# Linear attention's norm as large operations, and depthwise filters by taps over the whole image

### What does this kernel compute?

```python
# layer 0: deformable attention; the depthwise 3x3 filter gives q, k, v
qkv = x @ w_qkv + b_qkv
qkv = conv2d(qkv.transpose(0, 3, 1, 2), w_dw, padding=1, groups=3 * c) + b_dw[None, :, None, None]
...
k_list.append(deform_sample(kv[0, :, i], off, mask, dil, dil * PAD))
...
# layer 1: linear attention; its output is normalised over the channels
q = softmax(q, axis=-1) * (1.0 / np.sqrt(DIM_HEAD))
k = softmax(k, axis=1)
context = einsum('bnhd,bnhe->bhde', k, v / n)
out = einsum('bhde,bnhd->bnhe', context, q)
out = einsum('bhwd,dc->bhwc', out.reshape(b, h, w, DIM), w_out) + b_out
mu = mean(out, axis=-1, keepdims=True)
var = mean(square(out - mu), axis=-1, keepdims=True)
out = (out - mu) * rsqrt(var + LN_EPS) * ln_scale
```

### What does the change do?

The mixing matrix of the output projection has its row mean taken away, so that each output token comes out of the matmul with mean zero. ScalarE, which evicts each bank of outputs, also writes its squares. VectorE then gets the variance from one reduction over the squares, and multiplies with the scale and the root in operations over 128x4096. The filters of batches 1 to 3 use the whole-image form that batch 0 had: one operation of 128x4096 for each tap, accumulated in SBUF. The transposes of v move from slot 37 to slot 36, and `points` has 37 slots.

```diff
--- before.py
+++ after.py
@@ -195,8 +195,7 @@
         blocks = st.sb("blocks", [P, P])
         late = area[:, 7 * N:AREA]
         mix = late[:, 8 * NT:8 * NT + C]
-        lst = late[:, 12 * NT:18 * NT].rearrange("p (t k) -> p t k", k=6)
-        lmv = late[:, 18 * NT:20 * NT].rearrange("p (t k) -> p t k", k=2)
+        mmean = late[:, 12 * NT:12 * NT + 1]
         lve, lrt, lsc = (late[:, (20 + i) * NT:(21 + i) * NT] for i in range(3))
 
         NB = 4
@@ -327,7 +326,7 @@
             return begun(t + 1)
 
 
-        PG, LG = 38, 47
+        PG, LG = 37, 47
         alone = [("qkv", (f, g), 5 + i) for i, f in enumerate((1, 2, 0)) for g in range(NG)] + [("vf", g, 9) for g in range(NG)]
         alone += [(kind, 0, 17) for kind in ("qt", "offc", "offs")]
         alone += [("qt", g, 19) for g in range(1, NG)] + [("offc", g, 20) for g in range(1, NG)] + [("offs", g, 28) for g in range(1, NG)]
@@ -796,6 +795,8 @@
                                 act.wait_ge(a_rec, stored(min(BATCH - 1, b + 2)))
                                 act.wait_ge(l_out, b * 32)
                             ins = act.activation(k_t[:, 4 * g:4 * g + 4, :].rearrange("p t d -> p (t d)"), bank, ACT.Copy)
+                        if kind == "o":
+                            ins = act.activation(fin[:, 4 * g:4 * g + 4, :].rearrange("p t d -> p (t d)"), bank, ACT.Square)
                         ins.then_inc(l_act, 1)
                     yield
 
@@ -882,14 +883,6 @@
                         step_a(dve.tensor_scalar(to, win, wd_s[:, f, 0:1], bd_s[:, f:f + 1], ALU.mult, ALU.add))
                     else:
                         step_a(dve.scalar_tensor_tensor(to, win, wd_s[:, f, t:t + 1], to, ALU.mult, ALU.add))
-
-            def filtered(f, g, dst):
-
-                acc = ps_c[:, :].rearrange("p (a b) -> p a b", b=W)
-                to = dst[:, g * 512:g * 512 + 512].rearrange("p (a b) -> p a b", b=W)
-                step_a(dve.tensor_scalar(acc, window(f, g, 0), wd_s[:, f, 0:1], bd_s[:, f:f + 1], ALU.mult, ALU.add))
-                for t in range(1, TAPS):
-                    step_a(dve.scalar_tensor_tensor(acc if t < TAPS - 1 else to, window(f, g, t), wd_s[:, f, t:t + 1], acc, ALU.mult, ALU.add))
 
             def points(b):
                 pj = plan(b)
@@ -994,21 +987,19 @@
                         filtered_whole(0, q_img, BOTTOM, 3, TAPS)
                         step_a(margin(Y, H))
                         dve.sem_inc(a_dw, 3)
-                    for f, slots in ((0, (8, 9, 9, 10, 10, 11, 11, 12)), (1, range(14, 22)), (2, (26, 27, 28, 29, 30, 32, 34, 35))):
-                        for g in range(NG):
-                            if b == 0 or slots[g] != slot:
+                    for f, slots in ((0, (9, 9, 10, 10, 11, 11, 12, 12, 12)), (1, (14, 15, 16, 17, 18, 19, 20, 21, 21)),
+                                     (2, (26, 27, 28, 29, 30, 31, 32, 34, 35))):
+                        for t in range(TAPS):
+                            if b == 0 or slots[t] != slot:
                                 continue
-                            if f == 0:
-                                dve.wait_ge(a_act, acted(b) + min(NG, g + 2))
-                            elif g == 0:
-                                dve.wait_ge(a_act, acted(b) + (3 * NG if f == 1 else PA))
-                            filtered(f, g, img[f])
-                            if g == NG - 1:
+                            if t == 0:
+                                dve.wait_ge(a_act, acted(b) + (NG, 3 * NG, PA)[f])
+                            filtered_whole(f, img[f], t0=t, t1=t + 1)
+                            if t == TAPS - 1:
                                 finished(f)
                     if slot == 36 and b:
                         dve.wait_ge(a_mst, b * 32 + 32)
                         blocks_of(1)
-                    if slot == 37 and b:
                         blocks_of(2)
                     if 26 <= slot < 30:
                         for g in range(2 * (slot - 26), 2 * (slot - 25)):
@@ -1068,26 +1059,22 @@
                         dve.wait_ge(l_rest_in, b * 80 + 80)
                         dve.wait_ge(a_rec, stored(min(BATCH - 1, b + 2)))
                         step_l(dve.tensor_scalar(mix, ps_c[:, P:2 * P], ksum[:, :], 1.0 / N, ALU.mult, ALU.mult))
-                        dve.scalar_tensor_tensor(mix, bl_s, float(HC) ** 0.5 / 4, mix, ALU.mult, ALU.add).then_inc(l_mixc, 1)
+                        step_l(dve.scalar_tensor_tensor(mix, bl_s, float(HC) ** 0.5 / 4, mix, ALU.mult, ALU.add))
+                        step_l(dve.tensor_reduce(mmean, mix, AX, ALU.add))
+                        step_l(dve.tensor_scalar(mmean, mmean, 1.0 / C, None, ALU.mult))
+                        dve.tensor_scalar(mix, mix, mmean, None, ALU.subtract).then_inc(l_mixc, 1)
                     if slot == 44:
                         dve.wait_ge(l_act, b * LJ + LJ)
-                        for t in range(NT):
-                            ins = dve.bn_stats(lst[:, t, :], k_t[:, t, :])
-                        step_l(ins)
+                        step_l(dve.tensor_reduce(lve, fin, AX, ALU.add))
+                        step_l(dve.tensor_scalar(lve, lve, 1.0 / C, 1e-5, ALU.mult, ALU.add))
+                        dve.sem_inc(l_lvar, 1)
                     if slot == 45:
-                        for t in range(NT):
-                            ins = dve.bn_aggr(lmv[:, t, :], lst[:, t, :])
-                        step_l(ins)
-                        step_l(dve.tensor_scalar(lve, lmv[:, :, 1], 1e-5, None, ALU.add))
-                        dve.sem_inc(l_lvar, 1)
                         step_l(dve.tensor_copy(ls_p, ls_s))
+                        step_l(dve.tensor_tensor(k_t, k_t, ls_p.unsqueeze(1).broadcast_to([P, NT, C]), ALU.mult))
                     if slot == 46:
                         dve.wait_ge(l_lstd, b + 1)
                         inverse_root(dve, step_l, lrt, lve, lsc)
-                        for t in range(NT):
-                            ins = dve.tensor_scalar(fin[:, t, :], k_t[:, t, :], lmv[:, t, 0:1], lrt[:, t:t + 1], ALU.subtract, ALU.mult)
-                        step_l(ins)
-                        step_l(dve.tensor_tensor(fin, fin, ls_p.unsqueeze(1).broadcast_to([P, NT, C]), ALU.mult))
+                        step_l(dve.tensor_tensor(fin, k_t, lrt.unsqueeze(2).broadcast_to([P, NT, C]), ALU.mult))
                         step_l(dve.tensor_tensor(fin, fin, l_tok, ALU.add))
                         dve.sem_inc(l_fin, 1)
                     yield
```

### What does the profiler show before the change?

One profiled execution on the slowest core, in us unless ns is written; L12 is line 12 of the kernel. 1 busy time (PEld: TensorE's weight loads), 2 busy tenths in 40 slices (PEclk: granted clock), 3 DMA queues, 4 the chain that ended last, 5 costly groups with the idle time before them and its releaser, 6 DMA issues. The chain is left out here.

```text
span 9502.7 us, 106096 instructions
## 1 busy us (share of the span) xinstructions
PE 2874.7 (30%) x40912; PEld 2125.1 (22%) x40912; DVE 5708.3 (60%) x6645; ACT 1461.5 (15%) x3352; POOL 5076.7 (53%) x4907
## 2 busy tenths in 40 slices
PE   5011011100100001100100001000255576999997
PEld 2000000000100000000000001000133465888885
DVE  4786858685455468585554555545473664555553
ACT  1000000000000001000100000000122232444442
POOL 3577777777777767777777757777000420000000
PEclk8555555555555555555555555555678787999998
DMA  4443454346333344346333343333223343222224
GB/s 103 104 113 106 114 146 107 109 113 155 101 101 101 100 115 111 109 114 156 100 101 101 101 113 107 101 101 99 45 37 143 99 106 96 63 66 65 68 65 181
DMA packets 892967, 982.35 MB, mean 103 GB/s; under 512 B 356116, under 2 KB 715144, under 8 KB 887432
## 3 DMA queue, kind: packets, MB, share of 16 engines
q0 software_dynamic: 224032, 612.67, 21.9%
q1 hardware_dynamic: 565768, 319.94, 13.8%
q10 hardware_dynamic: 102752, 43.68, 1.7%
HBM read 805.47 MB, written 164.01 MB: 102 GB/s over the span
## 5 line engine op out<-in xcount | busy, mean ns | idle before, releaser
L547 POOL DMA_INDIRECT l_rec<-records,l_row x4608 | 4853.7, 1053 | 1784.5 <-issue 1509.8
L1126 DVE TENSOR_TENSOR l_rec<-l_rec,l_psv 128x4608 f32<-128x4608 f32 x128 | 634.0, 4954 | 1855.6 <-DMA l_rec<-records,l_row 1794.8
L698 PE MATMUL l_pso<-l_wo,l_att_c 128*128 128x128 f32 x256 | 101.7, 501 | 4947.9 <-issue 3743.8
L698 PEld LDWEIGHTS l_pso<-l_wo,l_att_c 128*128 128x128 f32 x256 | 64.0, 311 | 5012.7 <-issue 3788.7
L1144 DVE TENSOR_REDUCE l_att_t<-l_rec 128x128 f32<-128x4608 f32 x128 | 1004.7, 7849 | 4.4
L2433 DVE COPY l3p_mix<-l3p_ps 128x512 f32<-128x512 f32 x1024 | 659.5, 686 | 572.7 <-PE l3p_ps L2309 572.7
L810 ACT ACTIVATE l_prob<-l_score,l_low 128x9 f32<-128x9 f32 x512 | 148.0, 291 | 4457.1 <-DVE l_psv L1127 1415.6
L2395 ACT ACTIVATE l3p_mix<-l3p_ps 128x512 f32<-128x512 f32 x1024 | 556.8, 596 | 659.9 <-PE l3p_ps L2309 659.9
L2270 POOL COPY l3p_four<-l3p_fil 128x128 f32 (+1 forms) x64 | 18.6, 291 | 1194.1 <-PE l3p_psm L2362 1193.9
L1142 DVE TENSOR_TENSOR l_rec<-l_rec,l_psv 128x4608 f32<-128x4608 f32 x128 | 634.0, 4953 | 13.8 <-DVE l_psv L1140 4.3
L1127 DVE TENSOR_REDUCE l_psv<-l_rec 128x144 f32<-128x4608 f32 x128 | 635.0, 4961 | 4.4
(11 more groups left out here) (354 smaller groups left out, 5564.0 us busy)
## 6 DMA issues: line engine op xcount, KB each, us to landing
l_rec<-records,l_row POOLq DMA_INDIRECT x4608
l2b_w<-l_w SPq DMA_DIRECT2D x32, 1024.0 KB, 11.0
records<-l_area SPq DMA_DIRECT2D x48, 512.0 KB
l_row<-meta SPq DMA_DIRECT2D x124, 154.0 KB
l_x_hat<-l3a_xout ACTq DMA_DIRECT2D x32, 512.0 KB, 4.8
l3p_xin<-l_x_hat SPq DMA_DIRECT2D x128, 128.0 KB, 3.1
l_y_raw<-l3p_yr SPq DMA_DIRECT2D x64, 256.0 KB, 3.2
l3p_yin<-l_y_raw SPq DMA_DIRECT2D x128, 128.0 KB, 2.9
```

Source lines behind the costliest of these rows:

```text
L547: pool.indirect_dma_start(out=rec[:, r, c % HT, :], out_offset=None, in_=records[b].rearrange("r c d -> r (c d)"), in_offset=bass.Indirect ...
L698: pe.matmul(ps_p, att_c[:, :], wo0_s[:, :], start=True, stop=True).then_inc(s_proj, 1)
L1126: step(dve.tensor_tensor(keys, keys, asked.broadcast_to([P, GROUPS, TAPS * CORNERS, HC]), ALU.mult))
```

### How fast was the old version?

| | us |
|---|---|
| median of 3 runs | 9500.77 (9499.86 to 9504.25) |
| profiled execution: time, span | 9504.49, 9502.7 |
| VectorE busy in the span | 5708.3 (60%) |
| GpSimd busy in the span | 5076.7 (53%) |
| L547 indirect gathers on GpSimd, 4608 operations | 4853.7 busy, 1509.8 idle by issue |
| L1126 first operation of a tile on VectorE, 128 | 634.0 busy, 1855.6 idle before it, 1794.8 of it for the gather |
| L892 filter taps into PSUM, 504 operations of 128x512 | 381.0 busy, 756 ns each |
| L884 filter taps over 4096 elements (batch 0), 8 operations | 4485 ns each |

### What was predicted before the run?

The prediction took GpSimd's gathers, not VectorE, to set the pace while tiles run. It summed 9501 - 28 (standstills) - 26 (last tile) - 17 (stretch to linear 3's load) - 4 (linear 3's norm) = 9426 us, range 9406 to 9458.

### Did it help?

The kernel now needs 0.75% less time.

The changed kernel takes 9430.26 us (median of 8, 9422.53 to 9441.9) against 9503.11 us, a ratio of 0.9925 with a 95% interval of 0.9914 to 0.9936: 0.75% faster. The profiled execution has a span of 9430.7 us, 72.0 us less than before. VectorE fell from 5708.3 to 5519.7 us of busy time, while GpSimd rose from 5076.7 to 5192.0.

The account below looks back on a forecast made before the run.

Parts of the forecast that it names:

- GpSimd sets the pace of the tiles: While tiles run, GpSimd's gathers and not VectorE set the pace: 1.40 us each, 50.3 us for a tile's 36.
- The standstills of GpSimd at the norm of linear 0 and 1 go: At the norm ending linear 0 and 1, two large operations replace 64 small ones and GpSimd's waits go: -28 us.
- The filters are slack: VectorE's filters lie where gathers set the pace, so making them cheaper (some 55 against 40 us) counts as 0.
- the rival that the prediction priced at 80 us: Long SBUF-to-SBUF taps slow GpSimd's gathers: 5% on roughly 1,600 us costs 80 us, about 9506 us; no separate chance given.
- The last tile follows the last gather at once: At the end of the tiles, without linear 2's statistics ahead, the last tile starts at about 6666, not 6692.06: -26 us.
- From the last tile to the load of linear 3: Without linear 2's scaling and store, this stretch takes an estimated 37 us in place of 54.2: -17 us.
- Linear 3's own norm: In linear 3's norm VectorE saves about 8 us and ScalarE's squares give back 4: -4 us.

### Why the time came out as predicted, and where the sum was off

The prediction was 9426 us within 9406 to 9458; the changed kernel takes 9430.3 us against 9503.1, a ratio of 0.9925 (0.9914 to 0.9936). The main cause is the one it named. The old norm of linear attention has 64 small VectorE operations for the statistics, and while GpSimd issues gathers at its steady pace most of them come out one in 1.40 us; they held VectorE for 72.6 us at the end of linear 0 (the linear attention of batch 0), where the large operations take 9.5. Adding 64 one-element memsets to the changed kernel cost 65.5 us of its gain (9495.8 us). The new norm with the old filters and 37 slots took 9415.8 us, better than the whole change, and the old norm with the old filters and 37 slots 9490.4; the spans of these two traces, which differ in the norm alone, are 71.4 us apart: the last tile starts 2.8 us after the last gather instead of 53.9 (51.1 us), the last gather starts 12.8 us earlier, and the rest falls in linear 3 and behind it.

Point by point, by the traces, whose spans differ by 72.0 us:

- GpSimd sets the pace of the tiles. Right for most of them: VectorE's busy time fell by 188.6 us and its waits for gathers grew by 478.7. It was wrong as far as it meant that VectorE can't slow GpSimd (see the filters).
- The standstills of GpSimd at the norm of linear 0 and 1 go, worth 28 us at the last gather. Right in kind: with the new norm and the old filters the last gather started at 6633.9 instead of 6663.2 us, 29.3 us earlier. But 16.4 of these the 37 slots bring with the old norm too, where the prediction counted on the slots at the last tile only. In the whole change it came at 6650.4, only 12.8 us earlier.
- The filters are slack, counted as 0. This step failed. A tap over the whole image takes 4.5 us with both inputs in SBUF, and a gather issued meanwhile takes mostly 4.0 to 4.2 us in place of 0.95 to 1.10; 78 gathers take over 3.5 us, 72 of them beside a tap. The last gather came 16.4 us later than with the filters in PSUM, and the kernel took 14.5 us more. With the old norm and 37 slots, the new filters made it slower than the kernel before (1.0020, 1.0011 to 1.0030), and the last gather 30.2 us later than with the old filters. The argument read "VectorE busy for 187.64 of 200 us and still 143 gathers" as proof that VectorE can't slow GpSimd, but in that stretch the filters wrote into PSUM in pieces of 0.76 us. This was the mechanism of the rival that the prediction priced at 80 us; it is real, at a fifth of that.
- The last tile follows the last gather at once, 26 us. Right: the lag fell from 28.85 to 2.70 us, 26.2 less.
- From the last tile to the load of linear 3, 17 us less. Right: 54.18 to 35.83 us, 18.4 less. Putting the slots back to 38 in the changed kernel lengthened this stretch by 10 us.
- Not forecast: the load of linear 3 no longer runs behind the store of linear 2, and its first statistics start 13.2 us after its issue in place of 20.6, 7.4 less.
- Linear 3's own norm, 4 us. Measured 7.3: from the first statistics to the final store 107.5 us became 100.2. ScalarE's squares take 0.59 to 0.77 us each, and each starts about 0.5 us after the copy before it, which is still running.

The sum 12.8 + 26.2 + 18.4 + 7.4 + 7.3 = 72.1 us is the difference of the traces, up to rounding. That the forecast of 75 came so near is in part luck, since two errors nearly cancel: the filters' 16.4 us not taken off, and 10.7 us of the tail not put in.

How much of the gain is the norm's and how much that of the three slots (`points`, a slot shorter now, runs three times ahead of linear 2's end) has no single answer. With 37 slots alone the kernel before gained 24.8 us (ratio 0.9977; 17.1 by the spans of the traces); putting 38 back cost the changed kernel 26 us, of which 17.5 are traced. Not all of that is the mere position behind the last tile: with the old norm the 37 slots also nearly halved a standstill, 53.06 to 29.75 us.

Why a hold of 273 us on the gathers costs 16 is shown in part. After a hold or a standstill GpSimd takes 44.7 to 44.8 us for a tile's 36 gathers, for one to five tiles, and then about 50.1 again. In the changed kernel a tile under taps took up to 61 us and the tiles right behind 44.8. What it is that allows the faster pace for a while, and why VectorE's operations come one in 1.40 us otherwise, no run here tells. What is shown is that the operands don't matter for the latter, and that the two go together: right after a standstill of 29.75 us, 32 scalings ran in 8.47 us while gathers were issued, where the same 32 took 34.6 us at the steady pace.

The Trainium skill, "SBUF — State Buffer", section "Who interferes with whom", states that a VectorE instruction with two SBUF inputs contends with a GpSimd instruction that reads SBUF, and one with at most one SBUF input, outside its fast two-port modes, doesn't. The traces agree: under operations of 4.4 us with both inputs in SBUF a gather took 4.0 to 4.2 us, and under equally long ones with one input in PSUM 0.98 to 1.24. The same section infers that a `tensor_tensor` doesn't hold up the making of DMA descriptors on GpSimd; for these indirect gathers a `tensor_tensor` of 4.4 us with both inputs in SBUF did (4.11 us), and the measurement decides. The page doesn't say that a GpSimd instruction can fit between short ones; here pieces of 0.75 us one behind another left a gather at 1.27 us.

### What carries over to other kernels?

While GpSimd issues many indirect DMAs, count VectorE's side work in operations and not in elements: here, after at most 23 in a row, each cost about 1.4 us, except right after GpSimd had stood still. Make such work few and large, but give a large operation an input in PSUM, or cut it to about the length of a gather, so that it doesn't hold the gathers; pieces are operations too, and past some twenty they come slowly again. Look also at what falls behind the last step of a long pipeline: moving it a few slots earlier was worth 17.5 us here, in its own length and in the traffic it put in front of the next load.

### What did the runs show of the hardware?

- 21 one-element memsets took 0.32 us together and nearly all of the following ones came one in 1.40 us while gathers ran, with 0.06 us of work each. Right after a standstill of GpSimd of 29.75 us, 32 scalings of 128x128 ran in 8.47 us although gathers were issued.
- A gather of 0.95 us took mostly 4.0 to 4.2 us (at most 5.25) beside a 4.4 to 4.5 us VectorE operation with both inputs in SBUF, 1.27 us beside operations of 0.75 us with both inputs in SBUF that followed one another without a pause, and about 2.5 us beside a tensor_scalar of 128x4096 that took 2.41 us with a single input in SBUF. Beside reductions of 4.4 to 7.8 us with one SBUF input it stayed at 0.94 to 1.24.
- 36 gathers took 50.1 us in the steady state and 44.7 after a standstill of 30 to 53 us, for about five tiles: five times 5.4 us, 27 us, come back. So a standstill costs less than its length. It may be that the delays of taps and norm can't both be recovered in this way, which would fit the filters' larger cost with the old norm (30.2 us at the last gather against 16.4), but no run tests it.
